# Products of constants on TensorE at nine places of a graph attention kernel

**Trace summary.** How to read it: one execution, slowest core, us unless ns; L and a number is a source line. 1 busy time by engine, 2 the same in 40 slices (tenths; PEclk the granted TensorE clock), 3 DMA queues, 4 the chain that set the end, 5 groups by cost and what they waited for, 6 DMA issues and landing times. The chain is left out here.

```text
span 3457.5 us, 50881 instructions
## 1 busy us (share of the span) xinstructions
PE 3224.4 (93%) x17780; PEld 2302.2 (67%) x17780; DVE 2714.8 (79%) x8079; ACT 1735.3 (50%) x3111; POOL 189.0 (5%) x166
## 2 busy tenths in 40 slices
PE   6899898999999999999998999999998899999997
PEld 4566676667666677766775667766676677776665
DVE  4788788887668888887757888888776888888776
ACT  3544444445554444445564444444556444444554
POOL 0000000000000000000000000000000000000000
PEclk8999999999999999999999999999999999999999
DMA  6100101020100000102010000002100000000000
GB/s 179 49 1 1 50 1 49 1 85 26 37 13 1 1 25 1 37 26 85 13 37 1 1 25 1 37 1 72 40 25 25 1 1 25 1 25 1 1 1 25
DMA packets 43901, 88.88 MB, mean 26 GB/s; under 512 B 5984, under 2 KB 27904, under 8 KB 43648
## 3 DMA queue, kind: packets, MB, share of 16 engines
q1 hardware_dynamic: 43648, 85.65, 7.4%
HBM read 70.96 MB, written 14.68 MB: 25 GB/s over the span
## 5 line engine op out<-in xcount | busy, mean ns | idle before, releaser
L1295 PE MATMUL acc<-feat,p 128*128 128x258 f32 x4096 | 969.7, 388 | 31.0 <-ACT p L1477 29.7
L1295 PEld LDWEIGHTS acc<-feat,p 128*128 128x128 f32 x4096 | 776.6, 192 | 190.7 <-ACT p L1477 49.8
L1477 ACT ACTIVATE p<-xt,st 128x512 f32<-128x512 f32 x640 | 445.9, 720 | 564.7 <-DVE xt L1812 558.2
L1812 DVE SCALAR_TENSOR_TENSOR xt<-s_row,n8t,vu 128x512 f32<-128x512 f32 x768 | 551.3, 745 | 225.8 <-PE vu L1274 191.5
L1334 PE MATMUL vu<-yT,w1h 128*128 128x512 f16 x1536 | 462.0, 383 | 35.4 <-ACT ph L1493 19.8
L1490 ACT ACTIVATE p<-vu,b1c 128x512 f32<-128x512 f32 x384 | 264.0, 687 | 402.2 <-PE vu L1334 396.1
L1618 DVE CUSTOM_DVE_ANT_0 junk<-t_row,mask 128x512 bf16<-128x512 f32 x640 | 404.6, 686 | 1.0
L1505 POOL TENSOR_TENSOR rstd<-vare,neg_half 128x4 f32<-128x4 f32 x160 | 188.3, 1177 | 3261.4 <-DVE vare L1676 3261.4
L1349 PE MATMUL acc<-w2h,ph 128*128 128x256 f16 x1536 | 364.2, 273 | 0.0
L1349 PE MATMUL acc<-w2l,ph 128*128 128x256 f16 x1536 | 364.0, 273 | 0.0
L1272 PE MATMUL vu<-maskT,ident_big 128*128 128x512 fp8e4 x768 | 296.3, 386 | 38.0 <-DVE xt L1812 34.4
(11 more groups left out here) (156 smaller groups left out, 3984.9 us busy)
## 6 DMA issues: line engine op xcount, KB each, us to landing
adj_sb<-in_adj_dram SPq DMA_DIRECT2D x64, 512.0 KB, 4.2
x_in<-in_x_dram SPq DMA_DIRECT2D x8, 1024.0 KB, 5.6
out_dram<-x_cur SPq DMA_DIRECT2D x16, 512.0 KB, 3.0
adj_sb<-in_L_gnn_W_dram SPq DMA_DIRECT2D x6, 1024.0 KB, 6.8
w1h<-w_split SPq DMA_DIRECT2D x9, 512.0 KB, 3.2
w1l<-w_split SPq DMA_DIRECT2D x9, 512.0 KB, 4.3
w2h<-w_split SPq DMA_DIRECT2D x9, 512.0 KB, 6.0
w2l<-w_split SPq DMA_DIRECT2D x9, 512.0 KB, 7.1
```

Of the source, the lines that this page charges most:

```text
L1295: last = pe.matmul(acc[:, c, 0:R], p32[:, s, c * P:(c + 1) * P], moving(g, a)[:, j, :], start=(j == 0), stop=(j == NC - 1 and a not in (0, ...
L1477: act.activation(p32[:, s, :], xt[:, A % RING, :], ACT.Exp, bias=t_j).then_inc(p_made, 1)
L1812: dve.scalar_tensor_tensor(out=xt[:, A % RING, :], in0=s8_row[g][:, half * HALF:(half + 1) * HALF], scalar=n8t[g][:, j:j + 1], in1=vu[:, T ...
```

**Old kernel.**

- time, median of 3 runs: 3457.44 us (3456.59 to 3458.82)
- the profiled execution's own time: 3459.41 us
- its span: 3457.5 us
- TensorE matmul busy: 3224.4 us (93%)
- VectorE busy: 2714.8 us (79%)
- ScalarE busy: 1735.3 us (50%)
- mean granted TensorE clock: 0.974

**Task.**

```python
e = leaky_relu(s_i[:, None] + s_j[None, :], 0.2)
e = where(adj > 0, e, -big)
h_prime = softmax(e) @ Wh                                # six attention passes per graph ("att" 0 to 5)
x = layernorm(x + act(h_prime))
ff = gelu(h @ W1 + b1) @ W2 + b2                         # three passes per graph ("ffn" 0 to 2)
```

**Patch.** A new step of TensorE, `warm`, waits until the last product in a bank of `misc` has been read, and then multiplies constants (the identity with the first weights) into that bank a given number of times. Nobody reads the result. It is put at nine places of the timetable: 27 products for each of the last three pairs, and 15 for the first, 96 in all.

```diff
     "slot_0": [
+        ("warm", 0, (0, 3), "P14.6355"),
+        ("warm", 0, (0, 3), "P14.5445"),
...
     "slot_1": [
+        ("warm", 0, (0, 4), "P13.9995"),
+        ("warm", 0, (0, 2), "P12.9995"),
...
     "slot_3": [
+        ("warm", 0, (0, 2), "P14.2495"),
...
     "slot_7": [
+        ("warm", 0, (0, 6), "P22.3325"),
...
     "slot_9": [
+        ("warm", 0, (0, 1), "P-1.0005"),
...
     "slot_10": [
+        ("warm", 0, (0, 4), "P12.9995"),
+        ("warm", 0, (0, 2), "P-1.0005"),
...
+                    def keep_warm(bank, count):
+
+                        if held[bank]:
+                            pe.wait_ge(*held[bank])
+                        for _ in range(count):
+                            pe.matmul(misc[:, bank, 0:R], ident_f[:, :], wg[:, 0, 0, :], start=True, stop=True)
...
+                        if name == "warm":
+                            keep_warm(*rest)
```

**Outcome.** Run time went up by 0.62%.

| | before | after |
|---|---|---|
| time, median | 3458.61 us (6 runs, 3456.59 to 3461.24) | 3479.48 us (6 runs, 3477.06 to 3482.33) |
| ratio | | 1.0062, interval 1.0049 to 1.0075 |
| the profiled execution's own time | 3459.41 us | 3477.06 us |
| its span | 3457.5 us | 3475.2 us |
| TensorE matmul busy | 3224.4 us | 3267.9 us |

The change is slower by 20.9 us. VectorE's work is the same, TensorE's matmul busy time is 43.5 us more, and the mean clock has hardly moved.

The account below looks back on a forecast made before the run. TensorE was taken to bound most of the kernel, at full clock. Gains of 10 + 2 + 2 - 1 = 13 us, 11 after VectorE absorbs some, gave 3446 us, range 3434 to 3460.

Parts of the forecast that it names:

- The forecast's own terms: Whole kernel: 10 us (slots 1 and 10) + 2 (slot 7) + 2 (slot 0) - 1 (small places) = 13 us gained.
- That the clock falls behind some waits, and that products in a wait can hold it: Slots 1 and 10: clock averages 0.68 and 0.59 over 4 us behind waits; holding it gains about 10 us.
- The forecast for this place: Slot 10: four products in the gap cost nothing and hold the clock, gaining 4 x 1.6 us.
- Sixteen of this width take 3.65 us, so one takes 0.23 us and all 22 us: Price of the 96 added products on TensorE, most of it expected to fall inside waits.
- The three small places cost about 0.3 us a pair: Slots 3, 9 and 10: small added products cost about 0.3 us a pair, 1 us in the sum.
- put off the next matmul by 0.7 us: Slot 7: six products start 0.65 us before the gap ends, need 1.4 us, so delay the next matmul.
- 0 to 1 us gained: Slot 7, four times: the overrun is about half of what a kept clock returns; 2 us in the sum.
- some 0.2 us: Slot 0: the second three products wait for half of a copy and overrun the 2.78 us gap by this.
- 2 us in all: Slot 0: gain, as the first three products shorten the slow stretch by perhaps 1 us.
- I expect the clock to hold there: Slots 1 and 10: four products fill about 40% of the gap; 3 x 1.3 + 4 x 1.6, about 10 us gained.
- The strongest way to the other side: Rival: products do not hold the clock, only overruns in slots 7, 0 and elsewhere remain, about 3464 us; slower given 0.10.

**Why the prediction missed.**

The main cause of the 20.9 us is the products' own time on TensorE where they do not fit into a wait, with nothing won back from the clock (mean 0.9742 against 0.9743). With every product half as wide, and all places, counts and waits kept, the kernel took 3464.14 us in place of 3479.48: 15.3 us of the loss went with half of the products' width. Part of these 15 us is clock, as its mean rose from 0.9742 to 0.9762. With the clock's share taken out by an estimate (0.7 of the work that the low clock took at most, as TensorE was busy in 0.7 of the time at half clock), the products cost 21 us in the change and 12 us at half the width.

The forecast's own terms come to about 17 us won through the clock and 4 to 5 us of overruns. It failed on both: by the same estimate the overruns cost 21 us, and the clock of the whole kernel gave nothing.

- **That the clock falls behind some waits, and that products in a wait can hold it: right, at one place.** With only the four products of slot 10 the kernel took 3454.38 us, ratio 0.9989 (0.9980 to 0.9998). Four products fit into a wait of 2.3 us behind a bank that was long free, and the clock behind it was 1.00 where it had averaged 0.59 over 4 us. The forecast for this place was 6.4 us, the run gave 4.7. It had counted four pairs, and in the fourth the clock was 1.00 before as well. In the trace of the whole change 1.7 us were gained in each of the first three pairs, and 1.0 to 1.1 of it were given back before the next pair's slot 0.
- **"Sixteen of this width take 3.65 us, so one takes 0.23 us and all 22 us": the step that failed first.** The profile counts a float32 product as two instructions (192 for 96 products), so one costs 0.46 us and all 44 us; TensorE's busy time grew by 43.5 us. The Trainium skill, FP8 and Floating Point Precision, section Matmul Precision, states that a true float32 product takes four passes through the array. The trace agrees: 0.46 us for 258 columns is 1.8 ns a column, and a bf16 product of 512 columns starts 0.22 us ahead of the next, 0.43 ns a column, so the factor is 4.2.
- **"The three small places cost about 0.3 us a pair": 2.1 us a pair.** Slot 3 has no wait, and two products put off everything behind them by 0.87 us. In slot 9 the step brings a wait of its own, 0.54 us for ScalarE to read the bank, and costs 1.24 us. The start of slot 10 cost nothing. With only these three the kernel took 3466.72 us against 3459.08, 7.6 us more, where the sum had 1.
- **Slot 7: "put off the next matmul by 0.7 us", "0 to 1 us gained": 2.0 us lost a pair.** That the products must wait for the bank, and start about 0.65 us before the wait ends, was right. They then took 2.7 us at full clock and 5.3 us at half, not 1.4; the clock gave back at most 1.7 of it.
- **Slot 0: an overrun of "some 0.2 us" and "2 us in all" gained: 1.6 us lost.** The second three products ran at half clock and overran the wait by 1.7 us in two of the three pairs; the first three put off the next step by 0.4 us. Only in the third pair was the clock better, and 1.3 us were won.
- **"I expect the clock to hold there" in slot 1: it held behind the filled wait, and in two of the three pairs fell behind a later one.** In the first pair it applies to, it fell some 9 us later and for twice as long (3.4 us of work in place of 1.7). In the last it held altogether, and 2.1 us were won. Slots 0 and 1 alone took 3462.25 us, 3.2 us slower, where 6 us of gain had been counted on.
- **The strongest way to the other side, "so few products do not hold the clock, and all that is left is the overruns", 3464 us: nearest to what happened, at half the price.** The clock did hold behind filled waits, but on the whole kernel nothing of it was left. As a sum of overruns at 0.23 us a product it is by chance also the time of the kernel with half-wide products, 3464.14 us, as there the clock was better as well.
- **What no term of the sum had: the times of the parts do not add, because the clock's gains do not.** Alone the parts change the time by -4.7 (slot 10 after tile 13), +7.6 (the three small places), 0.0 (slot 7) and +3.2 us (slots 0 and 1), together by +20.9. The six products of slot 7 alone are free, since the clock improves at waits that they do not touch (0.9769 against 0.9743), and in company they cost 14 us (without them the kernel took 3465.05 us). With the clock's share taken out as above, the parts cost -0.4, 10.2, 6.4 and 6.4 us, 22.6 in all, and the whole 21.0. The Trainium skill, TensorE: Matmul & The Clock Gate, Part 1, states that the activity monitor's window runs free and does not start anew with a kernel, so the point at which the clock changes varies. The traces fit that: behind the same wait of slot 7 the kernel after had 3.4, 3.4, 6.8 and 0 us at half clock in its four pairs. That after a delay at one place the clock falls otherwise at later ones is seen in the traces; why the whole change gets no clock back and each of its parts alone does is not shown.

**What to carry to other kernels.**

Before filling idle time, price the filler in the form in which the profile counts it: take a row of the same type and width, and count how many rows the source line issues for one call. A filler is free only where the wait is still long when its buffer comes free. What does not fit into the rest of the wait is added, and where there is no wait the whole of it: here at slots 0, 3, 7 and 9, which hold 15 of the 27 products of a pair. A gain through the clock is measured on the whole kernel and place by place, as a fall that is prevented behind one wait can come back behind a later one. To compare variants, set their mean clocks beside their times: here four parts that seemed to cost 6.1 us together and 20.9 in one kernel cost 22.6 and 21.0 once the clock's share was out.

**What the runs showed of the hardware.**

- The granted clock was 1.00 or 0.50 in every stretch of every trace, the two levels of 2.4 and 1.2 GHz. The same six products took 2.88 us at the one and 5.53 us at the other.
- Behind the same wait of 2.28 us in slot 10 the clock of the kernel before fell in three of the four pairs (0.59 over 4 us in the second) and stayed at 1.00 in the fourth. With four products of 0.46 us within that wait it stayed at 1.00 in all of them.
- Over these ten kernels, which differ by at most 44 us of TensorE work in 3460, the mean clock went from 0.9734 to 0.9777, which is (0.9777 - 0.9734) x 3460 = 15 us, at most the work that it took. That is three quarters of what the change itself cost. The kernel without slot 7's products took between 3457.96 us (clock 0.981) and 3475.11 us (0.974), the widest spread of all.
